# A longer ring of row buffers, a new split of the batches, and projections two batches ahead

### What is the reference?

```python
# B = 16 batches, s = 512 tokens, d = 128; 16 heads of 8; E = 8 experts, 256 hidden, top 2
mod = (silu(c) @ wmod).reshape(16, 6, 1, -1)
sa, ca, ga, sb, cb, gb = mod[:, 0], ..., mod[:, 5]     # ga, gb kept at least 0.25 from zero
h = layernorm(x) * (1 + ca) + sa
# attention
Q, K, V = (h @ Wq.T).reshape(H, b, s, 8), (h @ Wk.T).reshape(H, b, s, 8), (h @ Wv.T).reshape(H, b, s, 8)
atten = softmax(einsum('hbqd,hbkd->hbqk', Q, K))
y = einsum('hbqk,hbkd->hbqd', atten, V).reshape(b, s, -1) + h
x = x + ga * (y - mean(y, axis=(1, 2))) / sqrt(var(y, axis=(1, 2)) + 1e-5)
# experts
h = layernorm(x) * (1 + cb) + sb
top_vals, top_idx = top_k(h @ gate_w, 2);  gate_scores = softmax(top_vals)
expert_out[e] = (silu(h @ w1[e] + b1[e]) * (h @ w2[e] + b2[e])) @ w3[e] + b3[e]
x = x + gb * sum over the two chosen e of gate_scores[e] * expert_out[e]
```

### What does the change do?

The ring of row buffers grows from four to seven, with the buffers of weighed rows left at four under a name of their own (`Y_RING`). SyncE's order in the expert part is new: seven row loads first, then for each block the load of the seventh block ahead and its piece; after the first group, for each batch the load of its results and then a row load. VectorE sums batch b at block b + 3 of the second group instead of b + 2. The groups are batches 0 to 11 and 12 to 15, which gives 31 and 15 blocks. The pieces for the last two batches are put closer together, and some of them go to other engines: for batches 14 and 15 ScalarE makes `f_norm` and the second copy of the rows, VectorE the first, and GpSimd no longer does. The running counts of the two groups (`in_all`) lie apart. The pieces of GpSimd and TensorE are moved in the same way as those of VectorE shown here; the second group's count is taken at block 18 instead of 26.

In the attention part the projections of batch b + 2 are made in stage b, at steps 3, 4, 6 and 11, and their stores and loads on SyncE's queue are ordered anew. GpSimd makes `x_norm` and `z` in place of ScalarE. In the drain stage the small products lie at later steps.

```diff
-GROUPS = ((0, 13), (13, 16))
+GROUPS = ((0, 12), (12, 16))
...
-RING = 4
+RING = 7
+Y_RING = 4
...
     uses = [
-        (0, "x_turn", b + 1, 0), (1, "max_rows", b - 1, 1), (2, "q", b + 1, 0), (3, "k", b + 1, 0),
-        (4, "v", b + 1, 0), (5, "h_turn", b - 3, 0), (7, "logits", b - 3, 0), (8, "mean", b - 2, 0),
-        (9, "max_rows", b, 0), (10, "var", b - 2, 0), (12, "pos", b - 3, 0), (15, "z_turn", b - 2, 0),
+        (1, "max_rows", b - 1, 1), (5, "h_turn", b - 3, 0), (7, "logits", b - 3, 0), (12, "pos", b - 3, 0), (8, "mean", b - 2, 0),
+        (9, "max_rows", b, 0), (10, "var", b - 2, 0), (15, "z_turn", b - 2, 0),
     ]
+    uses += [(q, what, b + 2, 0) for q, what in ((3, "x_turn"), (4, "q"), (6, "k"), (11, "v"))]
+    if b == 0:
+        uses = [u for u in uses if u[2] == 0]
+        uses += [(q, what, 1, 0) for q, what in enumerate(FRONT)]
+        uses += [(q, what, 2, 0) for q, what in zip((6, 7, 8, 11), FRONT)]
     if b == NB:
-        uses = sorted(uses + [(3, "count", 0, 0)])
-    return [u for u in uses if 0 <= u[2] < NB]
+        uses = [(1, "max_rows", b - 1, 1), (3, "count", 0, 0), (9, "h_turn", b - 3, 0), (11, "logits", b - 3, 0),
+                (12, "mean", b - 2, 0), (14, "var", b - 2, 0)]
+    return sorted(u for u in uses if 0 <= u[2] < NB)
...
                     sp.wait_ge(s_split_q[3], b + 1)
+                    sp.wait_ge(s_q_landed, b * LOADS * DMA)
...
                 if n >= RING:
-                    sp.wait_ge(s_y_scattered[n % RING], n // RING * BT * DMA)
+                    scattered(sp, n - RING)
...
+            def front(b):
+                for what in FRONT:
+                    front_store(b, what)
+
+            def loads(b):
+                q_load(b)
+                v_load(b)
+                k_load(b)
+
             def stage(b, par):
-                if has(b, 0, NB - 3):
-                    x_load(b + 2)
+                if b == 0:
+                    x_load(2)
+                    front(1)
+                    loads(1)
                 if has(b, 2, NB + 1):
                     x_back_load(b - 2)
                 if has(b, 3, NB + 2):
                     x2_store(b - 3)
                     mod_load(b - 3)
-                if has(b, 0, NB - 2):
-                    front_store(b + 1, "x_turn")
-                if b in (1, 2):
-                    idle_fill(2 * b - 2)
+                if has(b, 1, NB - 2):
+                    q_load(b + 1)
+                    v_load(b + 1)
+                if has(b, 0, NB - 4):
+                    x_load(b + 3)
                 if has(b, 2, NB + 1):
                     inv_store(b - 2, par)
                     inv_load(b - 2, par)
+                if has(b, 1, NB - 2):
+                    k_load(b + 1)
                 if b == NB:
                     idle_store(0)
-                if has(b, 0, NB - 2):
-                    front_store(b + 1, "q")
-                    front_store(b + 1, "v")
-                    q_load(b + 1)
-                    front_store(b + 1, "k")
-                    v_load(b + 1)
-                    k_load(b + 1)
+                if b in (1, 2):
+                    idle_fill(2 * b - 2)
+                if has(b, 0, NB - 3):
+                    front(b + 2)
                 if has(b, 1, NB):
                     back_load(b - 1, 1 - par)
...
             mod_load(NB - 2)
-            sp.wait_ge(s_b, NB * STEPS)
+            sp.wait_ge(s_b, (NB - 1) * STEPS)
 
             def piece(n):
 
                 steps = {
-                    1: lambda: (inv_store(NB - 1, 1), inv_load(NB - 1, 1), x2_store(NB - 2), x_back_load(NB - 1)),
-                    17: lambda: (x2_store(NB - 1), mod_load(NB - 1)), 28: lambda: idle_store(1),
+                    0: lambda: (inv_store(NB - 1, 1), inv_load(NB - 1, 1)),
+                    2: lambda: (x2_store(NB - 2), x_back_load(NB - 1), mod_load(NB - 1)),
+                    12: lambda: x2_store(NB - 1), 19: lambda: idle_store(1),
                 }
                 if n in steps:
                     steps[n]()
-                b = n - BLOCKS[0] - RING + 1
-                if 0 <= b < GROUPS[0][1]:
-                    result_load(b)
-                    if b >= 2:
-                        f_store(b - 2)
-
-            for n in range(N_BLOCKS):
+
+            for n in range(RING):
                 row_load(n)
-                piece(n - RING + 1)
-            late = N_BLOCKS - RING + 1 - BLOCKS[0] - RING + 1
-            for b in range(late, NB):
+            for n in range(BLOCKS[0]):
+                if n + RING < N_BLOCKS:
+                    row_load(n + RING)
+                piece(n)
+            for b in range(NB):
                 result_load(b)
-                f_store(b - 2)
+                if BLOCKS[0] + b + RING < N_BLOCKS:
+                    row_load(BLOCKS[0] + b + RING)
+                if b >= 2:
+                    f_store(b - 2)
             f_store(NB - 2)
...
+            def x_normal(b):
+
+                pool.wait_ge(s_x_rstd, b + 1)
+                pool.wait_ge(s_misc_full, misc_index("x_turn", b - 1) + 1)
+                for t in range(TT):
+                    pool.tensor_scalar(x_norm[:, t], x_in[:, t], x_mv[:, t, 0:1], x_rstd[:, t:t + 1],
+                                       ALU.subtract, ALU.mult).then_inc(s_x_norm, 1)
...
+            def y_normal(b):
+
+                pool.wait_ge(s_y_rstd, b + 1)
+                if b:
+                    pool.wait_ge(s_z, b)
+                pool.tensor_tensor(y_scale[:], mod[:, 2, b:b + 1], y_rstd[:], ALU.mult).then_inc(s_y_scale, 1)
+                pool.wait_ge(s_y_scale, b + 1)
+                if b:
+                    pool.wait_ge(s_misc_full, misc_index("z_turn", b - 1) + 1)
+                pool.tensor_scalar(z[:], y[:], y_mean[:], y_scale[:], ALU.subtract, ALU.mult).then_inc(s_z, 1)
...
-                    0: lambda: (front_x2(NB - 2), end_inv(NB - 1)), 3: lambda: end_stats(NB - 1),
-                    5: lambda: front_top(NB - 2), 6: lambda: front_pick(NB - 2),
-                    7: lambda: (front_score(NB - 2), end_dev(NB - 1)), 9: lambda: front_place(NB - 2),
-                    11: lambda: end_var(NB - 1), 13: lambda: end_shift(NB - 1),
-                    16: lambda: (end_x2(NB - 1), front_x2(NB - 1)), 21: lambda: front_top(NB - 1),
-                    22: lambda: front_pick(NB - 1), 23: lambda: front_score(NB - 1), 25: lambda: front_place(NB - 1),
-                    27: lambda: table(1),
+                    0: lambda: (front_place(NB - 3), end_inv(NB - 1)), 1: lambda: (end_x2(NB - 2), front_x2(NB - 2)),
+                    2: lambda: front_shift2(NB - 2), 3: lambda: (front_rows(NB - 2), end_stats(NB - 1)),
+                    5: lambda: (front_top(NB - 2), front_pick(NB - 2)), 6: lambda: (front_score(NB - 2), end_dev(NB - 1)),
+                    7: lambda: front_place(NB - 2), 8: lambda: end_var(NB - 1), 10: lambda: end_shift(NB - 1),
+                    11: lambda: (end_x2(NB - 1), front_x2(NB - 1)), 12: lambda: front_shift2(NB - 1),
+                    13: lambda: front_rows(NB - 1), 15: lambda: (front_top(NB - 1), front_pick(NB - 1)),
+                    16: lambda: front_score(NB - 1), 17: lambda: front_place(NB - 1), 18: lambda: table(1),
                 }
                 if n in steps:
                     steps[n]()
-                b = n - BLOCKS[0] - 2
+                b = n - BLOCKS[0] - 3
                 if 0 <= b < GROUPS[0][1]:
                     finish(b)
...
             def weigh(n):
                 dve.wait_ge(s_down, n + 1)
-                if n >= RING:
-                    dve.wait_ge(s_y_scattered[n % RING], n // RING * BT * DMA)
-                dve.tensor_tensor(y_rows[n % RING][:], y_bank[:].rearrange("p (t c) -> p t c", t=BT),
+                if n >= Y_RING:
+                    scattered(dve, n - Y_RING)
+                dve.tensor_tensor(y_rows[n % Y_RING][:], y_bank[:].rearrange("p (t c) -> p t c", t=BT),
                                   row_in[n % RING][:, :, AT_W:AT_W + 1].broadcast_to([P, BT, D]), ALU.mult)\
                     .then_inc(s_y_row, 1)
...
-                    if r in (14, 15) and has(b, 0, NB - 3):
-                        front_norm(b + 2, (2 * (r - 14), 2 * (r - 14) + 1))
-                    if r == 14 and has(b, 2, NB):
-                        end_z(b - 2)
-                    if r == 10 and has(b, 3, NB):
+                    if r == (13 if b == NB else 10) and has(b, 3, NB):
...
-                    3: lambda: evacuate("h_turn", NB - 2), 6: lambda: front_gap(NB - 2), 14: lambda: end_z(NB - 1),
-                    19: lambda: evacuate("h_turn", NB - 1), 22: lambda: front_gap(NB - 1),
+                    3: lambda: front_norm2(NB - 2), 4: lambda: row_copy(NB - 2),
+                    5: lambda: evacuate("h_turn", NB - 2), 6: lambda: front_gap(NB - 2), 11: lambda: end_z(NB - 1),
+                    13: lambda: front_norm2(NB - 1), 14: lambda: row_copy(NB - 1),
```

(114 more changed lines are left out.)

37 lines of the change are left out of this document (26 added, 11 removed).

### What does the profiler show before the change?

One profiled execution on the slowest core, in us unless ns is written; L12 is line 12 of the kernel. 1 busy time (PEld: TensorE's weight loads), 2 busy tenths in 40 slices (PEclk: granted clock), 3 DMA queues, 4 the chain that ended last, 5 costly groups with the idle time before them and its releaser, 6 DMA issues.

```text
span 1550.7 us, 20921 instructions
## 1 busy us (share of the span) xinstructions
PE 1168.5 (75%) x6443; PEld 491.4 (32%) x6443; DVE 953.1 (61%) x2077; ACT 826.6 (53%) x1536; POOL 693.8 (45%) x1000
## 2 busy tenths in 40 slices
PE   2597888887888888887887887678878885874452
PEld 1111221222222222222222221156656664653331
DVE  4487878888878878779878887233323333322234
ACT  2057776676776776677776777634333332331110
POOL 5112343664572663654654554245455446331123
PEclk9999997999888887889889998888888887886666
DMA  6456555456455455455456442321122114122257
GB/s 145 79 107 108 152 136 104 116 123 126 106 115 107 109 121 107 110 124 111 116 119 121 104 112 70 109 77 55 55 69 67 55 55 117 54 65 81 86 165 210
DMA packets 384515, 161.66 MB, mean 104 GB/s; under 512 B 289268, under 2 KB 355220, under 8 KB 380564
## 3 DMA queue, kind: packets, MB, share of 16 engines
q1 hardware_dynamic: 361940, 122.16, 37.0%
q0 software_dynamic: 9984, 20.60, 4.2%
q10 hardware_dynamic: 12480, 17.57, 3.4%
HBM read 87.94 MB, written 75.79 MB: 106 GB/s over the span
## 4 chain that ended last, share of the span: by engine, by line
PE 42%; DVE 17%; issue 10%; DMA 10%; POOL 7%; ACT 6%; SPq 5%; ACTq 1%; another core or an unknown queue 1%; POOLq 0%; DVEq 0%
PE bank L1579 12%; DVE neg_max L1002 10%; PE bank L1554 9%; POOL y_dram L924 5%; PE bank L1566 5%; ACT probs L1359 4%; DMA y_in<-y_dram 3%; DMA y_dram<-y_rows,row_in 3%; PE bank L1650 3%; DMA b_in<-b_dram 2%; PE bank L1507 2%; PE bank L1636 2%; PE bank L1637 2%; PE bank L1638 2%; PE bank L1623 1%
## 5 line engine op out<-in xcount | busy, mean ns | idle before, releaser
L1002 DVE TENSOR_REDUCE neg_max<-bank 128x1 f32<-128x512 f32 x1024 | 642.0, 683 | 164.0 <-PE bank L1554 153.2
L1359 ACT ACTIVATE probs<-bank 128x512 f32<-128x512 f32 x1024 | 548.4, 600 | 236.0 <-PE bank L1566 201.2
L1554 PE MATMUL bank<-Kt,Qt 48*128 48x512 bf16 x1024 | 368.5, 431 | 109.5 <-DVE neg_max L1002 51.6
L1566 PE MATMUL bank<-Qt,Kt 51*128 51x512 bf16 x1024 | 356.4, 423 | 29.3 <-ACT probs L1359 23.0
L924 POOL DMA_INDIRECT y_dram<-y_rows,row_in x184 | 178.6, 971 | 298.6 <-DVE y_rows L1254 254.2
L1579 PE MATMUL bank<-probs,Vt 128*16 128x512 f32 x2048 | 302.7, 666 | 0.1
L1554 PEld LDWEIGHTS bank<-Kt,Qt 48*128 48x128 bf16 x1024 | 73.0, 96 | 474.2 <-DVE neg_max L1002 351.0
L1437 ACT ACTIVATE ht_first<-bank 128x512 fp32r<-128x512 f32 x46 | 27.5, 597 | 244.9 <-PE bank L1623 212.2
L1623 PE MATMUL bank<-ident,row_in 128*128 128x128 f32 x184 | 43.4, 381 | 150.1 <-DMA b_in<-b_dram 81.5
L873 POOL DMA_INDIRECT rows_dram<-rows,slot x128 | 125.8, 983 | 45.3 <-issue 45.3
L1650 PE MATMUL bank<-w3b_cur,probs 128*128 128x128 f32 x736 | 130.9, 301 | 0.0
(11 more groups left out here) (183 smaller groups left out, 1306.0 us busy)
## 6 DMA issues: line engine op xcount, KB each, us to landing
o_dram<-o_sb ACTq DMA_DIRECT2D x64, 256.0 KB, 3.3
row_in<-rows_dram SPq DMA_DIRECT2D x46, 260.0 KB
y_in<-y_dram SPq DMA_DIRECT2D x16, 512.0 KB
q_dram<-q_parts SPq DMA_DIRECT2D x48, 128.0 KB, 4.6
k_dram<-k_parts SPq DMA_DIRECT2D x48, 128.0 KB
Qt<-q_dram SPq DMA_DIRECT2D x32, 192.0 KB
Kt<-k_dram SPq DMA_DIRECT2D x32, 192.0 KB
rows_dram<-rows SPq DMA_DIRECT2D x4, 1040.0 KB, 5.2
```

The source lines that it names most:

```text
L1002: dve.tensor_reduce(neg_max[:, side, a, col:col + 1], score_a[m % 3][:], AX_X, ALU.max, negate=True).then_inc(s_max, 1)
L1359: act.activation(probs[:, 4 * (j % 2) + (k ^ 1)], score_b[n % 3][:], ACT.Exp).then_inc(s_exp, 1)
L1554: pe.matmul(score_a[m % 3][:], Qt[b % BUFS][first:first + ROWS, n, P * c:P * c + P], Kt[b % BUFS][first:first + ROWS, n], start=True, stop ...
L1566: pe.matmul(score_b[m % 3][:], Kt[b % BUFS][first:first + ROWS + PARTS, n, P * c:P * c + P], Qt[b % BUFS][first:first + ROWS + PARTS, n], ...
```

### What were the times without the change?

| | before |
|---|---|
| median of 3 runs | 1552.95 us (1549.54 to 1562.96) |
| profiled execution, its own time | 1552.68 us |
| its span in the trace | 1550.7 us |
| PE busy | 1168.5 us, 75% |
| DVE busy | 953.1 us, 61% |
| ACT busy | 826.6 us, 53% |
| POOL busy | 693.8 us, 45% |
| mean granted TensorE clock | 0.863 of full speed |

### What did the forecast say?

The prediction took PE to bound the expert blocks up to 1315 us, and serial scatter, load and sum waits the late ones. Sum: 1553 - 67 (blocks) - 30 (attention) + 4 (tail) = 1460 us, range 1425 to 1495.

### What happened to the run time?

Faster: a run takes 5.3% less time than it did.

| | before | after |
|---|---|---|
| median | 1548.8 us (10 runs) | 1468.24 us (10 runs, 1456.33 to 1482.53) |
| ratio after / before | | 0.9474, 95% interval 0.9434 to 0.9515 |
| span in the trace | 1550.7 us | 1477.5 us |
| first transpose of expert rows | 1008.4 us | 1091.9 us |
| last block weighed | 1520.7 us | 1445.9 us |

The kernel became 5.3% faster. Stages are counted from one copy into `Vt` on GpSimd to the next, over 13 stages.

What follows compares the result with a forecast made beforehand.

Steps and rivals of the forecast that it cites:

- the block part: Expert blocks: all 46 at 9.7 us, 446 us instead of 513 us, so 67 us saved.
- the attention part: Attention stages: ScalarE relieved of 2.7 us a batch, Q and K landing earlier; 2 us for each of 15 batches, 30 us.
- The step that failed in the block part: First 31 to 32 expert blocks, up to 1315 us: PE is the bound at 9.7 us each; longer ring changes little.
- The late blocks: Last 13 expert blocks: scatter, result load and next block's work wait in series, 14.3 us each; expected to reach 9.7 us.
- The step that failed in the attention part: Attention stages: ScalarE gives up x_norm and z, 2.7 us a batch, and Q and K land earlier; 30 us saved.
- The rival of the forecast: POOL delays z by 5 us a batch, late blocks stay at 14 us: about 1600 us; slower given 0.02.
- The tail: After the last block: 30 us stays, plus 2 to 5 us as four batches await the last scatter; 4 in the sum.

### Why was the prediction right in its time and wrong in its parts?

The forecast was 1460 us, range 1425 to 1495; 1468.24 us was measured. That it came so near is luck, by two errors that cancel: the block part was expected to save 67 us and saved 158; the attention part was expected to save 30 us and lost 83.

- **Main cause of the gain: row loads seven blocks ahead.** The whole gain lies in the expert blocks, 512 us before and 354 us after. With the ring set back to four buffers and all else of the change kept, that part took 526 us and the kernel 1644.83 us. So without the ring there is no gain; the other parts of the block order (sums three blocks behind their loads, the shorter routing, the new split of the batches) give none by themselves. Whether seven buffers in the old order would have given it all was not run.
- **The step that failed in the block part** was the claim that PE is the bound up to 1315 us and a longer ring changes little there, taken from PE's busy share of 79% at a clock of 0.84. The first 31 blocks fell from 10.1 to 8.0 us each, and with the ring back at four they took 9.8 us. The trace of the kernel before had shown it: its weighings are 7 and 12 us apart in turn, and PE waits for the rows of every second block. The timeline of one such wait in the kernel before:

```profile
1107.70 0.96 POOL L924 DMA_INDIRECT y_dram<-y_rows,row_in  x1 [0.30 <-issue]
...
1110.10 0.34 SPq L607 DMA_DIRECT2D row_in<-rows_dram  x1
...
1112.86 1.11 PE L1623 MATMUL bank<-ident,row_in 128*128 128x128 f32 x4 [3.67 <-DMA b_in<-b_dram]
```

  A block's scatter lands, only then is the row load four blocks on issued, and PE stands 3.7 us. The view of waits put 81.5 us in 21 waits on these loads over the kernel before. Up to 1315 us it is 62.8 us in 17 waits, nearly all of the 64 us that PE was idle there. An estimate from the same trace gives the pace: over blocks 6 to 25 it took 33.7 us from a block's transposes to the end of the issue of its scatter, 1.5 us more to the row load four blocks on, and 3.7 us from there to the transposes of those rows. That is 38.9 us for a round of four buffers, 9.7 us a block, the measured pace: the length of the round set it, and not PE's work. With seven buffers the row loads were issued 21.6 us ahead of the transposes.
- **The late blocks** were read rightly: scatter, result load, sum, next block in series, 18.5 us a round. Expected were 9.7 us, measured 6.6 us, because the price of a block was itself taken from a stretch with waits in it, and because those waits lowered the clock. PE was busy 367 us for the block part before and 322 us after with the same matmuls; the granted clock was 0.80 and 0.92. The windows of one late round before, 3 us each, show how (after the length: busy us of PE, PEld, DVE, ACT and POOL with their counts, then the granted clock, the DMA share and GB/s):

```profile
1388.00:1391.00 3.00, 3.00 (x10) 2.42 (x9) 1.27 (x3) 0.60 (x1) 1.15 (x2) 0.50 0.00 0
1391.00:1394.00 3.00, 3.00 (x17) 2.20 (x15) 0.00 (x0) 2.06 (x3) 2.39 (x3) 0.98 0.20 66
1394.00:1397.00 3.00, 1.79 (x12) 1.23 (x11) 0.00 (x0) 0.64 (x2) 0.30 (x1) 1.00 0.13 29
1397.00:1400.00 3.00, 0.00 (x0) 0.00 (x0) 0.00 (x0) 0.00 (x0) 0.00 (x0) 0.66 0.66 189
1400.00:1403.00 3.00, 0.00 (x0) 0.00 (x0) 0.11 (x1) 0.00 (x0) 0.00 (x0) 0.50 0.54 176
1403.00:1406.00 3.00, 0.22 (x1) 0.25 (x2) 2.93 (x5) 0.00 (x0) 0.00 (x0) 0.50 0.00 0
```

  PE idles from about 1396 us, the clock goes from 1.00 to 0.50 (1.2 GHz), and the next round's products start at it, 0.43 us apart where at full clock they are 0.23. So a busy PE is no sign that PE is the bound: part of the busy time was made by the waits. The Trainium skill, "TensorE: Matmul & The Clock Gate", part 1, says of this that "the default state is throttled, and activity releases the throttle"; the trace agrees, by the rows above.
- **The step that failed in the attention part** was to price only what engines give up (x_norm and z, 2.7 us a batch on ScalarE) and what lands earlier, and not what the earlier loads stand in front of. The stages grew from 58.0 to 63.0 us. Main cause of the loss: the load of the next batch's Q, six transfers, now stands at the head of a stage, just before the small move of the row maxima that pass B waits for and before the reciprocals' round trip that GpSimd waits for. The move took 9.8 to 14.1 us to be usable and PE stood for it in 12 stages, 50 us in all; the chain that ended last runs 59 us through it, and 2 us through the reciprocals. With Q's load alone moved behind the reciprocals, V's kept at the head, both waits were gone, the stages were 56.3 us and the kernel 1399.56 us; with Q's and V's both moved, 56.0 us and 1370.02 us; with V's alone moved, 61.1 us and 1454.01 us.
- **The rival of the forecast**, that GpSimd is too slow for z and x_norm, does not hold: with both back on ScalarE the stages stayed at 62.7 us and the kernel at 1461.08 us, 0.9483 of the kernel before against 0.9474 with the whole change.
- A part of the loss was not in the Q load: stage 0, which now makes the projections of batches 1 and 2 in turn, takes 63.2 us instead of 43.9, and did so in every kernel with projections two batches ahead. Against this stand shorter stages once the loads are in order: 56.0 us with Q's and V's loads moved, 57.1 us with the old attention part beside the same block part, about 1.1 us a stage where 2 us were forecast. The two come out even (1370.02 and 1365.31 us), so the earlier projections gained nothing here.
- **The tail** grew by 1.5 us, where 4 us were put into the sum.

Why the kernel with its old attention part put back reaches the expert rows at 987.7 us, and the kernel before only at 1008.4 us, was not separated by a run.

### What carries over to other kernels?

When a transfer is issued earlier, list the small, urgent transfers that are issued right behind it on any queue and ask what each costs if it lands ten microseconds later, as it did here; a load that is needed a stage later belongs behind them. A period that alternates between short and long (7 and 12 us) was here the mark of a ring that is too short, even where the mean busy share of TensorE looks like a bound. And a forecast that adds two halves should be checked half by half, since 1460 against 1468 us here hid errors of 91 and 113 us.

### What did the runs show of the hardware?

- Queues do not shield each other. The maxima move on ScalarE's queue, Q's load on SyncE's, and the move still became usable 9.8 to 14.1 us after its issue where Q's load had been issued within the 3 us before it or was still being issued. It cost PE no wait from 190 us on where Q's load came after it (the two kernels with Q's load late), nor in the kernel before, where the last of Q's transfers had been issued 4 to 11 us ahead of it. The Trainium skill, "DMA: Bandwidth & Descriptors", section "Issuing engines are not separate DMA queues", says that transfers started by different engines run on the same 16 DMA engines and interleave; the runs agree.
- The delay came though the DMA engines looked idle on average: from 604 to 636 us the mean busy share was 0.25 to 0.69, and 0.25 in the 8 us window in which PE stood. The trace's records of single packets show what the mean hides. The move is 96 packets of 256 bytes that take 0.02 us each. Those of the move at 616 us ran from 619.6 to 627.0 us, among the 96 packets of 8192 bytes of Q's load, which took 0.4 us each on average and up to 1.6 us. In the 12 stages the last packet of the move ended 9.3 to 13.3 us after the issue, and for the other move of the same stages, with no load of Q beside it, 0.9 us; with Q's load late it was 0.9 to 2.5 us for both. Which of the 16 engines each packet used is not in the records.
- The same 1,698 to 1,706 matmuls of the block part kept PE busy for 367 us at a mean clock of 0.80 with waits between blocks (365 us with the ring back at four), and for 317 to 322 us at 0.92 to 0.93 without them.
